# A two-image metaformer on eight cores: both images side by side, or one image after the other

## What was changed

Each image is now worked on by itself: the partition halves hold the top and the bottom half of one image, and an image has 4 chunks, three of 8 rows and one of 4 rows on each side (8 chunks in all, the same number of columns together). The bottom half is taken from the other end, so each chunk is loaded and stored with a stride between halves. Sums, circuit (`cfold` to `cs`), selection and mask are done for one image at a time; `select` reads 448 columns instead of 896. The reciprocal square roots of layers 1 and 2 that were guessed on ScalarE and refined on VectorE (5 of them) go to POOL like the rest. In the last part the route weight of each token is spread by matmuls (`wspread`), read to SBUF by ScalarE, multiplied and added on POOL (`wmul`, `wadd`) ahead of the mask; the mask is float16, spread by matmuls against a float16 identity (`mspread`), and a predicated copy on VectorE (`pick`) puts the processed tokens over the others. The table of times gives way to a list of stages with a bank for each; all orders and banks are new.

```diff
-ROWS = 8
-T = ROWS * W
-CHUNKS = PIX // T
+HALVES = 2
+SIDE = PIX // HALVES
 TL = 112
-TILES = T // TL
-NT = PIX // TL
-TOK = TILES * IMG
+QUARTERS = 4
+CHUNKS = IMG * QUARTERS
+ROWS_OF = (4, 8, 8, 8, 8, 8, 8, 4)
+ROW_AT = (0, 4, 12, 20, 0, 8, 16, 24)
+COLS = [r * W for r in ROWS_OF]
+T = max(COLS)
+TILES = [n // TL for n in COLS]
+MAX_TILES = T // TL
+IMAGE = [k // QUARTERS for k in range(CHUNKS)]
+AT_COL = [IMAGE[k] * SIDE + ROW_AT[k] * W for k in range(CHUNKS)]
+FIRST = [a // TL for a in AT_COL]
+NT = IMG * SIDE // TL
+SMALL = [0, 7]
+BIG = [[1, 2, 3], [4, 5, 6]]
+TOK = MAX_TILES * HALVES
...
+SIDES = [range(0, 1), range(1, 4), range(4, 8)]
+SIDE_OF = {k: g for g, chunks in enumerate(SIDES) for k in chunks}
+SIDE_COLS = [max(COLS[k] for k in chunks) for chunks in SIDES]
+SHIFT = [SIDE_COLS[SIDE_OF[k]] // TL - TILES[k] for k in range(CHUNKS)]
...
+decide 1 2; fgelu 5 1; fup 6 0 @6; ranks 0 @5; resid 5; select 1 3; mask 0; count 1 3 @0; fdown 5 @4; mspread 0 @5; decide 1
+3; select 1 4; count 1 4 @0; fgelu 6 0; wspread 2 @6; wspread 7 @7; wadd 4; wread 2; ffn 5; wread 5; wmul 2; wread 7;
+columns 1 @3; decide 1 4; wadd 2; select 1 5; count 1 5 @6; wspread 6 @0; decide 1 5; wmul 5; select 1 6; columns_read 1;
+fup 6 1 @1; count 1 6 @4; wadd 5; pick 0; fgelu 6 1; decide 1 6; wread 6; mspread 1 @7; out 0; mspread 2 @5; fup 7 1 @3; fup
+7 0 @1; select 1 7; count 1 7 @6; resid 6; pick 2; fdown 6 @0; decide 1 7; fgelu 7 1; hits 1; ffn 6; wmul 6; fgelu 7 0;
+ranks 1 @6; out 2; mspread 3 @3; pick 1; mask 1; wadd 6; mspread 4 @0; out 1; pick 3; mspread 5 @1; fdown 7 @3; pick 4; out
+3; pick 5; mspread 6 @0; mspread 7 @1; pick 6; out 4; out 5; out 6; ffn 7; wmul 7; wadd 7; pick 7; out 7
+"""
...
+        def in_dram(t, k):
+
+            step = (true_row(1, k) - true_row(0, k)) * W
+            return bass.AP(t.tensor, IMAGE[k] * C * PIX + true_row(0, k) * W, ((step, HALVES), (PIX, C), (1, COLS[k])))
...
+        def own_column(i, k, b):
+
+            return MW[:, IMAGE[k], natural(i, k) + b:natural(i, k) + b + 1].to_broadcast([TL, C])
...
+                elif name == "wmul":
+
+                    k, = piece
+                    done(pool, "fdown", k)
+                    done(pool, "wspread", k)
+                    pool.tensor_tensor(chunk(FT, k), chunk(FT, k), WB[:, slot(WB_RING, "wread", k), 0:COLS[k]],
+                                       ALU.mult).then_inc(s_wmul, 1)
...
+                elif name == "wadd":
+
+                    k, = piece
+                    pool.wait_ge(s_wmul, place("wmul", k) + 1)
...
                     pool.wait_ge(s_res4, place("resid", k) + 1)
-                    pool.tensor_tensor(chunk(X3, k), chunk(X3, k), chunk(FT, k), ALU.add).then_inc(s_res_pool, 1)
+                    pool.tensor_tensor(chunk(FT, k), chunk(FT, k), chunk(X3, k), ALU.add).then_inc(s_out1, 1)
...
-                elif name == "mask_wide":
-
-                    k, = piece
-                    act.wait_ge(s_mw, 1)
-                    n = place("mask_wide", k)
-                    if n >= MWB_RING:
-                        full(act, "out_spread", *before(MWB_RING, "mask_wide", k))
-                    act.activation(MWB[:, n % MWB_RING, :, :].rearrange("p t (i c) -> p t i c", i=2),
-                                   MW[:, :, k * TILES:(k + 1) * TILES].rearrange("p i t -> p t i").unsqueeze(3)
-                                   .to_broadcast([TL, TILES, 2, C]), ACT.Copy).then_inc(s_mwb, 1)
...
+                elif name == "wread":
+
+                    k, = piece
+                    full(act, "wspread", k)
+                    n = place("wread", k)
+                    if n >= WB_RING:
+                        act.wait_ge(s_wmul, place("wmul", *before(WB_RING, "wread", k)) + 1)
+                    frees(act.activation(WB[:, n % WB_RING, 0:COLS[k]], wide(k, "wspread", k), ACT.Identity,
+                                         bias=col["br"][:, 0:1]), "wspread", k)
...
+                elif name == "count":
+
+                    im, d = piece
+                    turn(*stage)
+                    pe.wait_ge(s_cnt[im], d + 1)
...
+                elif name == "ranks":
+
+                    im, = piece
+                    turn(*stage)
+                    pe.wait_ge(s_hits, place("hits", im) + 1)
+                    to = bank(*stage)[0:TL, 0:WCOLS]
+                    pe.matmul(to, col["tri"][0:TL, :], WE[:, im, 0, :], start=True, stop=False)
+                    pe.matmul(to, col["ones"][0:TL, :], CN[:, im:im + 1].to_broadcast([TL, WCOLS]), start=False, stop=False)
...
-                elif name == "out_spread":
-
-                    k, = piece
-                    pe.wait_ge(s_mwb, place("mask_wide", k) + 1)
-                    turn(*stage)
-                    for j in range(TILES):
-                        last = pe.transpose(flat(*stage)[:, j * TL:(j + 1) * TL], MWB[:, slot(MWB_RING, "mask_wide", k), j, :],
-                                            ident[0:TL, 0:TL])
...
+                elif name == "wspread":
+
+                    k, = piece
+                    pe.wait_ge(s_more, 16)
+                    done(pe, "back", 4, k)
+                    turn(*stage)
+                    for i, h in enumerate(HALF):
+                        one = col["route"][h, TRIES * i:TRIES * i + 1].to_broadcast([C, C])
+                        last = pe.matmul(wide(k, *stage)[h, :], one, chunk(XH4, k)[h, :], start=True, stop=True)
...
+                elif name == "mspread":
+
+                    k, = piece
+                    pe.wait_ge(s_mask, place("mask", IMAGE[k]) + 1)
+                    turn(*stage)
+                    for b in range(TILES[k]):
+                        for i, h in enumerate(HALF):
+                            last = pe.matmul(bank(*stage)[h, b * TL:(b + 1) * TL], own_column(i, k, b), ID16[:, :], start=True, stop=True)
+                    fills(last, *stage)
...
+                elif name == "hits":
+
+                    im, = piece
+                    border = BASE[0:TL, im, 0:1].bitcast(F32)
+                    done(dve, "columns", im)
+                    link(dve.tensor_scalar(WE[:, im, 0, :], WT[:, im, :], border, None, ALU.is_equal))
+                    dve.tensor_scalar(WG[:, im, :], WT[:, im, :], border, None, ALU.is_gt, ALU.add, accum_out=CN[:, im:im + 1])
...
+                    im, = piece
+                    full(dve, "ranks", im)
+                    bank_read(dve.scalar_tensor_tensor(WE[:, im, 2, :], bank("ranks", im)[0:TL, 0:WCOLS], float(TOP), WE[:, im, 0, :],
+                                                       ALU.is_lt, ALU.mult), "ranks", im)
+                    dve.tensor_tensor(MW[:, im, :], WE[:, im, 2, :], WG[:, im, :], ALU.add).then_inc(s_mask, 1)
...
-                elif name == "out_mul":
-                    k, = piece
-                    full(dve, "out_spread", k)
-                    done(dve, "fdown", k)
-                    dve.tensor_tensor(chunk(FT, k), chunk(FT, k), flat("out_spread", k)[:, 0:T],
-                                      ALU.mult).then_inc(s_free[BANK["out_spread", k]], 1)
...
+                elif name == "pick":
+
+                    k, = piece
+                    full(dve, "mspread", k)
+                    dve.wait_ge(s_out1, place("wadd", k) + 1)
+                    frees(dve.copy_predicated(chunk(X3, k), wide(k, "mspread", k).bitcast(I32), chunk(FT, k)), "mspread", k)
```

More of the change, by code:

```diff
@@ L92, in const_tables @@
                 idx = np.where(idx >> (n - 1 - c) & 1 == 1, idx ^ 1 << (n - 1 - t), idx)
[L94 to L103, removed]
+    circ = np.zeros((P, QOUT))
+    for m in range(QOUT):
+        circ[:, m] = 1.0 - 2.0 * (idx[ch] >> (n - 1 - m % n) & 1)
@@ new lines @@
+wmul 3; wadd 3; back 4 6 @1; back 4 7 @6; select 0 6; evac 4 7; fup 4 1 @4; evac 4 6; count 0 6 @0; decide 0 6; select 0 7;
+rlog 1 1 @1; fgelu 4 1; rlog_read 1 1; rlog 1 0 @6; fdown 2 @7; count 0 7 @1; rlog_read 1 0; select 1 0; resid 7; count 1 0
+@6; decide 1 0; fup 5 0 @4; fgelu 4 0; select 1 1; fgelu 5 0; fdown 4 @6; count 1 1 @0; columns 0 @4; decide 0 7; ffn 4; ffn
+2; columns_read 0; decide 1 1; wspread 5 @1; wspread 4 @0; select 1 2; wread 4; count 1 2 @5; wmul 4; hits 0; fup 5 1 @3;
+decide 1 2; fgelu 5 1; fup 6 0 @6; ranks 0 @5; resid 5; select 1 3; mask 0; count 1 3 @0; fdown 5 @4; mspread 0 @5; decide 1
@@ new lines @@
+3; pick 5; mspread 6 @0; mspread 7 @1; pick 6; out 4; out 5; out 6; ffn 7; wmul 7; wadd 7; pick 7; out 7
+"""
+IDLE_BANK = 7
+def order():
+    stages, bank = [], {}
+    for text in STAGES.split(";"):
+        name, *rest = text.split()
+        piece = tuple(int(n) for n in rest if n[0] != "@")
+        stages.append((name, *piece))
+        for b in rest:
+            if b[0] == "@":
+                bank[stages[-1]] = int(b[1:])
+    return stages, bank
+ORDER, BANK = order()
+STAGED = set(ORDER)
@@ L624, in done, with frees, fills, true_row @@
             engine.wait_ge(s_free[BANK[stage]], TURN[stage] + 1)
```

(217 more changed lines are left out.)

848 lines of the change are left out of this document (302 added, 546 removed), and 74 rows, old and new, of the table TIMETABLE.

## The program it belongs to

```python
# x: (16, 64, 56, 56); per core two images of 64 channels, 3136 pixels (tokens) each
x = x + _L0_conv_ref(_ln_c(x), W)       # gate: x * s[image, channel], s from the means over the WHOLE image
t = tokens(x)
t = t + _L0_ffn_ref(_ln_t(t), ...)      # 8 experts 64->128->64, gelu, top-2 of a softmax weighs them
x = from_tokens(t)
x = x + _L1_conv_ref(_ln_c(x), ...)     # binarised 1x5 and 5x1 convolutions, dilation 1 and 2
t = tokens(x)
t = t + _L1_ffn_ref(_ln_t(t), ...)      # per image the 1567 tokens with the largest route weight:
                                        #   y = (gelu(sel @ w1 + b1) @ w2 + b2) * w_sel; zero elsewhere
...
# in _L1_ffn_ref:
weights = (jnp.einsum('bsd,do->bso', x, wr) + br)[..., 0]
_, idx = jax.lax.top_k(weights, k)
sel_idx = idx[:, :kk]
```

## The kernel as it stood

| | before |
|---|---|
| median of 3 runs | 238.49 us |
| span of the profiled execution (slowest core) | 237.8 us |
| PE / DVE / ACT / POOL busy | 209.1 / 146.0 / 128.3 / 116.9 us |
| POOL powers `rstd` (112x8), 23 of them | 1640 ns each |
| first gated chunk `x1`, in the chain of waits | starts at 23.62 us |
| count of the last selection round, in the chain | at 219.16 us, 0.41 us |
| last `out_add`, in the chain | at 234.26 us, 0.91 us |

### Its profile

The page is one execution under the profiler, slowest core; times in us unless marked ns, Lnnn a source line. Parts: engine busy times, 40 slices in busy tenths (PEclk is TensorE's granted clock), DMA queues, the critical chain, the costliest instruction groups (busy, mean ns, idle before and its releaser), DMA issues.

```text
span 237.8 us, 3765 instructions; the slowest of 8 cores (233.6 to 237.8 us)
## 1 busy us (share of the span) xinstructions
PE 209.1 (88%) x1239; PEld 100.2 (42%) x1239; DVE 146.0 (61%) x352; ACT 128.3 (54%) x187; POOL 116.9 (49%) x95
## 2 busy tenths in 40 slices
PE   7964888989999797899999999999999599999581
PEld 3943652434423322344343344342456433444270
DVE  1693879894655996246567454547549413757765
ACT  2572278976634971646646535578434355745160
POOL 6550022068677166573957796748626941000042
PEclk9995589999999999999999999999999979999955
DMA  6930000083997000899913620000000000000015
GB/s 145 287 111 4 0 0 1 5 214 100 148 247 157 0 0 19 190 225 255 206 59 77 156 80 0 0 0 4 0 3 3 0 0 0 0 3 0 1 68 204
DMA packets 10547, 17.66 MB, mean 74 GB/s; under 512 B 1200, under 2 KB 10272, under 8 KB 10528
## 3 DMA queue, kind: packets, MB, share of 16 engines
q1 hardware_dynamic: 10384, 17.29, 29.7%
q10 hardware_dynamic: 144, 0.13, 0.2%
HBM read 15.61 MB, written 1.81 MB: 73 GB/s over the span
## 4 chain that ended last, share of the span: by engine, by line
PE 61%; DVE 22%; DMA 5%; POOL 5%; issue 5%; ACT 1%; SPq 0%; DVEq 0%; ACTq 0%; POOLq 0%
PE up L945 19%; PE bank_O L954 15%; PE bank_T L868 6%; PE bank_O L1024 5%; PE bank_N L876 3%; PE bank_O L971 3%; DVE norm_tok L1122 3%; POOL rstd L692 3%; DMA weight_bcast<-cw_scratch 2%; DVE var_sum L1104 2%; DMA const_early<-early 2%; DVE weighted L1226 1%; PE bank_O L868 1%; PE bank_N L999 1%; POOL x L701 1%
## 5 line engine op out<-in xcount | busy, mean ns | idle before, releaser
L701 POOL TENSOR_TENSOR x<-x,weighted 128x448 f32<-128x448 f32 x56 | 63.7, 1139 | 35.0 <-DVE weighted L1226 30.8
L812 ACT ACTIVATE gelu<-up,w_first 128x896 f32<-128x896 f32 x56 | 54.6, 1003 | 39.1 <-PE up L945 24.0
L692 POOL TENSOR_TENSOR rstd<-var_sum,minus_half 112x8 f32<-112x8 f32 x23 | 37.6, 1640 | 40.2 <-DVE var_sum L1104 40.2
L945 PE MATMUL up<-norm,w_first 64*128 64x448 f32 x224 | 52.9, 573 | 2.4 <-ACT gelu L812 1.7
L954 PE MATMUL bank_O<-gelu,w_more 128*64 128x448 f32 x224 | 50.5, 555 | 2.6 <-DVE weighted L1226 1.2
L1226 DVE SCALAR_TENSOR_TENSOR weighted<-bank_O,w_first,weight_bcast 128x448 f32<-128x448 f32 x56 | 37.6, 681 | 21.3 <-PE bank_O L954 17.9
L1104 DVE TENSOR_REDUCE var_sum<-square 112x8 f32<-112x520 f32 x28 | 19.2, 693 | 22.5 <-ACT square L736 22.2
L945 PEld LDWEIGHTS up<-norm,w_first 64*128 64x128 f32 x224 | 18.5, 185 | 26.0 <-issue 23.6
L954 PEld LDWEIGHTS bank_O<-gelu,w_more 128*64 128x64 f32 x224 | 12.8, 135 | 32.9 <-issue 32.4
L712 POOL TENSOR_TENSOR x<-x,x_in 128x448 f32<-128x448 f32 x3 | 4.0, 1338 | 33.1 <-DVE x_in L1312 33.1
L868 PE MATMUL bank_T<-const_early,x 128*112 128x128 f32 x120 | 17.6, 292 | 2.7 <-DVE x L1155 2.6
(11 more groups left out here) (162 smaller groups left out, 227.9 us busy)
## 6 DMA issues: line engine op xcount, KB each, us to landing
weight_bcast<-cw_scratch SPq DMA_DIRECT2D x54, 224.0 KB, 6.5
x_in<-x SPq DMA_DIRECT2D x7, 224.0 KB, 6.0
out<-x SPq DMA_DIRECT2D x7, 224.0 KB, 2.1
w_more<-more SPq DMA_DIRECT2D x1, 626.5 KB, 10.2
w_first<-weights SPq DMA_DIRECT2D x1, 596.0 KB, 9.2
const_late<-late SPq DMA_DIRECT2D x1, 228.5 KB, 7.5
const_early<-early ACTq DMA_DIRECT2D x1, 128.0 KB, 3.9
cw_scratch<-cw_rows SPq DMA_DIRECT2D x1, 112.0 KB, 2.2
```

What stands on the lines that cost most here:

```text
L692: pool.tensor_tensor(RS[:, layer - 1, k, :], VS[:, layer - 1, k, :], HALF_NEG[0:TL, :], ALU.pow).then_inc(s_rs, 1)
L701: pool.tensor_tensor(chunk(X2, k), chunk(X2 if e else X1, k), TMP[:, slot(TMP_RING, "mulw", k, e), :], ALU.add).then_inc(s_acc, 1)
L812: act.activation(G[:, n % G_RING, :, :], Z[BANK[stage]][:, :, 0:T], func, bias=bias[:, e:e + 1]).then_inc(s_free[BANK[stage]], 1)
L945: last = pe.matmul(Z[BANK[stage]][:, i, 0:T], w[h, e, :], src[h, k * T:(k + 1) * T], start=True, stop=True)
```

## A guess before measuring

TensorE was taken to set the pace over most of the span; 238.5 - 4 - 7 + 3 + 1 + 1 = 232.5 us, less 1 for fuller waits, gave 231.5 us, with 225 to 238 in 8 of 10 cases.

## Timing with the edit

The edit cost 15.3% of the run time.

The changed kernel took 275.03 us, the kernel before 238.61 us beside it: 1.153 times as long (95% interval 1.147 to 1.159), 36 us slower.

The account below looks back on a forecast made before the run.

Parts of the forecast that it names:

- The start: Up to the first gated chunk: it comes near 19 to 20 us instead of 23.6, limited by POOL's powers; 4 us less.
- The end: After the last selection round's count at 219.2 us: about 11 us remain instead of some 18; 7 us less.
- TensorE bounds the middle, and POOL grows to about 143 us: Over most of the span TensorE sets the pace; POOL's 117 us grow to about 143, still under TensorE.
- The strongest way to the slower side: POOL's longer queue delays powers at layers 2 to 4 and image 1's selection stands bare at the end: 241 us.
- The total of the engine work: Whole kernel: 238.5 - 4 - 7 + 3 + 1 + 1 = 232.5 us, perhaps 1 less from fuller waits, so 231.5.
- the second image's selection: Image 1's eight rounds begin after its last norm, with less TensorE work to hide about 20 us: some 3 us return.
- the spreading of weights: On TensorE: extra spreading of route weights adds 3 us, less 2 for removed transposes; 1 us charged in the sum.
- collisions on POOL: Around layers 3 and 4, from more powers, multiplies and adds on POOL: 1 us charged.
- fuller waits: Across the kernel, two independent images fill the waits more fully: may give 1 us more.

## Looking back

### Why the prediction was wrong

The main cause of the 36 us: every load of the input and every store of the result became a copy whose DRAM pattern has 2 (the image halves) as its outermost dimension, and such a copy ran on 2 of the 16 DMA engines. The trace of the changed kernel shows a DMA share of 0.13 and about 50 GB/s in both stretches, with two packets under way at a time (median); a packet of 1792 B took 74 ns (median), as it did in the loads of the kernel before, where 16 were under way. A core moves 2 x 64 x 3136 x 4 B = 1.61 MB each way, 33 us at 48 GB/s. With nothing altered but each such copy written as two of 64 partitions, the kernel took 229.54 us instead of 275.03, and ran 4.2% faster than the kernel before. The Trainium skill, "DMA: Bandwidth & Descriptors", in the section on why a DMA increments its semaphore by 16, says that the number of engines is the largest up to 16 that divides the slowest dimension, not counting those of size 1, on both sides. The trace agrees: 0.13 for 2, and in the kernel before with its stores cut to 122 and 124 partitions, 0.14 and 0.26.

- **The loads and stores were left out of the sum.** This is the step that failed. The prediction put nothing on them and gave no reason: its sum holds only if four chunks of input arrive at the pace of before and the end comes as soon after the last VectorE instruction. The loads cost 22.9 us (the time fell by that with the loads alone in halves) and the stores 20.6 us (with the stores alone), far more than all its terms together. The new pattern stood in the diff, and nothing in the profile of before could price it, since every copy of `x` there had 128 partitions outermost.
- **The start, 4 us forecast.** It put the first gated chunk (the first chunk multiplied by its channel gate) at 19 to 20 us instead of 23.6. In the changed kernel it came at 47.3, since TensorE waited 19.4 us in 7 waits for the input. With the copies in halves it came at 22.2 us: the true size of this term is 1.4 us. The prediction had POOL's powers limit this, four to six of them ahead of the first circuit (the chain of small steps that makes the gate). Seven stood there, five of them from 11.5 to 19.7 us without a gap. But the first image's four were done by 14.8 us, and POOL sat idle for 1.5 us between the last of the seven and the circuit's own power, so the second image's three were not what held it. One image's sums came 2.8 us sooner than those of both (the circuit's first step ran at 17.7 us instead of 20.5), and from there to the gated chunk it took 4.5 us instead of 3.2, with matmuls of the second image standing between the circuit's on TensorE.
- **The end, 7 us less from the last count of the selection.** The prediction took 219.2 us for that count and so some 18 us to the end before, as the table of the profile before has it. That was the seventh round's count; the eighth and last ran at 221.5 us, followed by the last choice of a digit (L1279), so 16.3 us remained:

```profile
219.16 0.41 PE bank_N L999 x2
...
221.56 0.39 PE bank_N L999 x2
...
222.48 0.17 DVE select_base L1279
```

With the copies in halves 14.0 us remain, where about 11 were forecast (214.2 to 228.2):

```profile
214.18 0.36 PE L843 MATMUL bank<-const_late,select_count 128*128 128x16 f32 x2
```

The term was 2.3 us, not 7. The multiply and the add did not all run ahead of the mask: the last two chunks' multiplies on POOL start at 218.4 and 221.8 us, each behind a ScalarE read, and the last one gives the end; and the stores take 4.5 us behind the last copy instead of 2.6.

- **TensorE bounds the middle, and POOL grows to about 143 us.** POOL measured 140.3 us and TensorE 214.1; with the copies in halves TensorE was busy for 92% of the span. A count over the route weights fell from 1147 to 679 ns, where 600 was forecast. The strongest way to the slower side that was named, POOL's longer queue and a bare second selection at 241 us, did not come: with the copies in halves, and every order kept, the kernel is faster than before.
- **The total of the engine work.** The sum of 231.5 us lies 2 us from the 229.54 us of the kernel with its copies in halves, and that is luck. Of the 9.6 us between the two profiled spans (237.8 and 228.2), the start gives 1.4 and the stretch from the last count 2.3, where 11 were forecast. The other 5.9 us were gained between these two marks, where the sum had charged 4 us in all (3 for the second image's selection, 1 for the spreading of weights and 1 for collisions on POOL, less 1 for fuller waits). So 7.3 us too much was hoped for at the ends and 9.9 us too little between them, and the two misses nearly cancel. Which of the parts (orders, banks, predicated copy, selection by image) made the 5.9 us was not separated.

The times of the variants, each to be read against the two kernels (the last three are single times):

| kernel | us |
|---|---|
| before | 238.6 |
| changed | 275.0 |
| changed, loads and stores in halves | 229.5 |
| changed, loads alone in halves | 252.2 |
| changed, stores alone in halves | 254.4 |
| changed, copies cut by columns, 2 still outermost | 278.9 |
| before, stores of 122 + 6 partitions | 263.6 |
| before, stores of 124 + 4 partitions | 253.6 |

### What to carry to other kernels

When a layout change gives a copy a new outermost dimension, look at that number before anything else: in these runs loads with 128 and with 64 outermost ran at a DMA share of 0.85 and 0.88, stores with 124 (4 x 31) at 0.26, and copies with 2 at 0.13. A DMA share that stands flat at 2/16 or 4/16 with nothing else running was the sign of it. Writing the copy as one for each value of the small dimension mended it here, at the price of more issues on the queue (about 0.6 us each in the loads). A sum over engines that leaves the copies at their old price is not finished while their patterns change.

### What the runs showed that was not expected

- The rate follows the number of engines: about 50 GB/s on 2 (45 to 52 in the windows of stores), 97 GB/s on 4, with the median packet of 1792 B at 74 ns in both. In the kernel before with its stores cut to 122 partitions, 28.9 us passed between the end of the last add and the end of the execution, against 2.6 with 128.
- Cutting the same copies by columns (runs of 896 B instead of 1792) left the rate about where it was, 45 GB/s in the stores against 48.
- A power on POOL over 112x4 took 1060 ns and one over 112x8 1641 ns, so half the elements cost 65% of the time: cutting chunks small adds to POOL (8.5 us for the eight small ones).
- A predicated copy of 128x448 with its mask in PSUM took 654 ns on VectorE, near the 615 ns of the plain multiply it stands in for:

```profile
L1129 DVE COPY_PREDICATED x<-bank,x_in 128x448 f32<-128x448 int32 x6 | 3.7, 654 | 0.2 <-PE bank L873 0.2
```
